# VectorE's gate product ahead of the four first inverses in the delta loop of a two-layer decoder kernel

## The chip, the cores and the metric

The kernel runs on one core of one Trainium2 chip (trn2). The metric is device time in microseconds (us) of one execution, the median of several runs. Engines are named as in the profile: PE is TensorE, DVE is VectorE, ACT is ScalarE, POOL is GpSimd, SP is SyncE; PEld is PE's weight load.

## The reference

Two decoder layers work on x of shape 64 x 64 x 128 (64 sequences of 64 tokens). Each layer is a self-attention, a cross-attention to ctx_1024 and a mixture of experts. The change lies in layer 1's self-attention, a gated delta rule with 8 heads of 64 channels. Cut to what matters:

```python
def step(carry, ins):
    s, mem = carry
    ...
    s = s * alpha[..., None]
    pred = jnp.einsum('bhk,bhkv->bhv', kt, s)
    s = s + (beta * kt)[..., None] * (vt - pred)[:, :, None, :]
    out = jnp.einsum('bhk,bhkv->bhv', qt, s)
    return ((s, mem), out)
...
y = y * jax.lax.rsqrt(jnp.mean(y * y, axis=-1, keepdims=True) + EPS) * head_norm_w
gate = jax.nn.sigmoid(jax.nn.silu(x @ Wu1 + bu1) @ Wu2 + bu2)
y = x + y @ Wo * gate
z = _rms(y, ff_norm_w)
y = y + jax.nn.silu(z @ Wff1) * (z @ Wff3) @ Wff2
```

The expression `y @ Wo * gate` is what the kernel calls the gated output: a product of the gate and the output projection.

## The kernel before, in words

The kernel is a row of stages with a barrier between them: attentions, the first mixture, `delta_front`, `delta`, `gated`, the second mixture. `delta` (from line 1995) treats the 64 sequences in 8 groups of 8, 512 tokens each. The recurrence over time is replaced by matrices of 64 x 64 for each sequence and head, of which a triangular one has to be inverted. Its parts:

- **Levels.** `diag` (L2218) and `products` (L2231) on PE multiply scaled keys with keys and queries, level by level (0 to 5), four head pairs `hp` each. `masked` on DVE (`copy_predicated`, L2684 and L2695) takes the results out of PSUM; between the levels DVE scales keys and queries (`scale_first` L2702, `scale` L2717 and L2719) and POOL scales the other side (L2610, L2611). PE has two pairs of banks for this, so the products of head pairs 2 and 3 wait until the masked copies of 0 and 1 have emptied theirs (`pair_free`, L2203).
- **Inverse.** `first_inverse` on DVE (L2721) makes the first approximation for a head pair: an add (L2725) and a transpose (L2728). Then come five rounds of `ax` (L2246, L2255) and `xw` (L2277) on PE, with copies by ACT. `ax(it, 1)` waits for the first inverse.
- **Front of the next group** (`front`): projections k and q (L2130, four each), the decays `al` (L2136), norms, `bk`, `bq`, `ct`, `bt`. POOL squares k and q (L2626).
- **Tail of the group before** (`tail`): norm of the output, the output projection `t_wo` on PE (L2169; matmuls at L2175), the product with the gate `t_gated` on DVE (L2751; instruction at L2757), `t_y` with the residual and its moments, `t_z`, and the feed-forward part.

The three run as a software pipeline: iteration `it` (from -2 on PE, -1 on DVE, up to 8) does the core of group `it`, the front of group `it + 1` and the tail of group `it - 1`. The order of each engine is written out by hand in its own block, as lists of calls under `if core`, `if front` and `if tail`. Each engine works off its own list in order; semaphores tie the lists together.

All of front and tail share two PSUM banks, `J`. The list `FILLS` (L1999) says in which order they are filled, alternately; `fill` on PE waits until the use two places back has been read:

```python
has("k", it + 1, 0, 1, 2, 3)
has("wo", it - 1)
has("q", it + 1, 0, 1, 2, 3)
```

So the second q projection goes to the bank of the output projection, and PE waits there for `wo_rd`, which `t_gated` on DVE sets. `t_gated` itself waits for `wo_ps` (the projection is complete), for the gate's load and for `x_y2` of the group before.

PE's order around the place is: products of level 0 with the k projections in between, `t_wo`, products of level 1 for head pairs 0 and 1, q projections 0 and 1, products of level 1 for head pairs 2 and 3, q projections 2 and 3, two of the `al`, `ax(it, 1)`.

Of the kernel before, what the change touches and what calls it, by code (L numbers as in the profile page):

```python
# [26 lines left out]
HDP = HD // 2  # L27
# [32 lines left out]
def build(nc, x, ctxT, ctx_tok, small, const, cmask, cmaskT, lmask, sel, norm_sel, w_self, w_cross, w_moe0, w_delta, w_moe1, b2, out,):  # L60
    with ExitStack() as top:
# [1933 lines left out]
        def delta():  # L1995
# [35 lines left out]
            def body(ctx, s, block):  # L2031
# [643 lines left out]
                def _(dve):  # L2675
                    link = link_of(dve, s["dve"])

                    def masked(g, stage_, hp):
                        n = 28 * g + 4 * stage_ + hp
                        l = stage_ - 1  # L2680
                        dve.wait_ge(s["products"], n + 1)
                        if stage_ == 0:
                            for eo in range(2):
                                last = dve.copy_predicated(AP[:, hp, eo, :, 1, :], lmu[:, LV, :].unsqueeze(1).to_broadcast([128, 4, 64]),  # L2684
                                                           PAIR[hp % 2][eo][:, 0:256].rearrange("p (b n) -> p b n", n=64))
                        else:
                            c = 1 << l
                            if l == 0:
                                dve.wait_ge(s["reset"], g + 1)
                            if l >= 2:  # L2690
                                dve.wait_ge(s["w_ps"], 20 * g + HDP * (l - 2) + hp + 1)
                            m_ = lmu[:, l, :].rearrange("p (m two c) -> p m two c", two=2, c=c)[:, :, 1, :]
                            m_ = m_.unsqueeze(1).to_broadcast([128, 8, 32 // c, c])
                            for eo in range(2):
                                last = dve.copy_predicated(second(AP[:, hp, eo, :, :, :].rearrange("p b i n -> p (b i) n"), c), m_,  # L2695
                                                           PAIR[hp % 2][eo][:, :].rearrange("p (u m c) -> p u m c", u=16, c=c)[:, 0:8, :, :])
                        last.then_inc(s["masked"], 1)

                    def scale_first(g, hp):
                        dve.wait_ge(s["products"], 28 * g + hp + 1)  # L2700
                        both = kq[:, g % 2, :, hp, :]
                        dve.tensor_tensor(both, both, al[:, g % 2, hp:hp + 1, :].to_broadcast([128, 2, T]), ALU.mult)\  # L2702
                            .then_inc(s["scaled_kq"], 1)
# [17 lines left out]
                    def first_inverse(g, hp):  # L2721
                        if g >= 1:
                            dve.wait_ge(s["y_ps"], 4 * (g - 1) + hp + 1)
                        dve.wait_ge(s["masked"], 28 * g + 4 + hp + 1)
                        link(dve.tensor_tensor(XT[:, hp, :].rearrange("p (u n) -> p u n", n=64),  # L2725
                                               AP[:, hp, :, :, 0, :].rearrange("p e b n -> p (e b) n"),
                                               eye2[:, :].unsqueeze(1).to_broadcast([128, 8, 64]), ALU.add))
                        dve.transpose(X[:, hp, :], XT[:, hp, :]).then_inc(s["x_t"], 1)  # L2728
# [17 lines left out]
                    def o_normed(g, j):  # L2746
                        dve.wait_ge(s["o_rstd"], HDP * g + j + 1)
                        dve.scalar_tensor_tensor(oT[:, j, :], oT[:, j, :], half_w[:, j:j + 1], nb[:, j % 2, :], ALU.mult, ALU.mult)\
                            .then_inc(s["o_normed"], 1)
# [25 lines left out]
                    def t_z(g):  # L2775
                        dve.wait_ge(s["y_rstd"], g + 1)
                        for i in range(4):
                            last = dve.tensor_scalar(zt[:, i, :], y2[:, i, :], yr[:, i:i + 1], None, ALU.mult)
                        last.then_inc(s["z_out"], 1)
# [55 lines left out]
                    for it in range(-1, NG + 1):  # L2835
                        core, front, tail = 0 <= it < NG, 0 <= it + 1 < NG, it >= 1
                        if core:
                            for hp in range(HDP):
                                masked(it, 0, hp)
                                scale_first(it, hp)  # L2840
                        if tail:
                            for j in range(HDP):
                                o_normed(it - 1, j)
                        if core:
                            for hp in range(HDP):
                                masked(it, 1, hp)
                                scale(it, 0, hp)
                            for hp in range(HDP):
                                first_inverse(it, hp)
                        if tail:  # L2850
                            t_gated(it - 1)
                        if core:
                            for hp in range(HDP):
                                masked(it, 2, hp)
                                scale(it, 1, hp)
                        if tail:
                            t_y(it - 1)
                        if front:
                            f_al(it + 1, 0)
                            f_al(it + 1, 1)  # L2860
                        if core:
                            for hp in range(HDP):
                                masked(it, 3, hp)
                                scale(it, 2, hp)
                        if front:
                            f_al(it + 1, 2)
                        if tail:
                            t_z(it - 1)
                        if core:
                            for hp in range(HDP):  # L2870
                                turned(it, 1, hp)
                        if front:
                            f_al(it + 1, 3)
                        if core:
                            for hp in range(HDP):
                                masked(it, 4, hp)
                                scale(it, 3, hp)
                            for hp in range(HDP):
                                turned(it, 2, hp)
                        drive = core and it + 2 < NG  # L2880
                        if drive:
                            membrane(it + 2, 0, 26)
                        if tail:
                            t_hidden(it - 1, 0)
                        if core:
                            for hp in range(HDP):
                                masked(it, 5, hp)
                                scale(it, 4, hp)
                            for hp in range(HDP):
                                turned(it, 3, hp)  # L2890
                        if tail:
                            t_hidden(it - 1, 1)
                        if front:
                            f_bc("bk", it + 1)
                        if drive:
                            membrane(it + 2, 26, 40)
                        if tail:
                            t_hidden(it - 1, 2)
                        if core:
                            for hp in range(HDP):  # L2900
                                masked(it, 6, hp)
                            for hp in range(HDP):
                                turned(it, 4, hp)
                        if tail:
                            t_hidden(it - 1, 3)
                        if front:
                            f_bc("bq", it + 1)
                        if drive:
                            membrane(it + 2, 40, 50)
                        if front:  # L2910
                            f_ct(it + 1, 0)
                        if drive:
                            membrane(it + 2, 50, 57)
                        if tail:
                            t_out(it - 1)
                        if drive:
                            membrane(it + 2, 57, S)
                        if front:
                            f_ct(it + 1, 1)
                            f_ct(it + 1, 2)  # L2920
                            f_ct(it + 1, 3)
# [465 lines left out]
```

## Time and profile before

| | |
|---|---|
| three runs | 2841.78, 2841.57 and 2834.48 us, median 2841.57 |
| profiled execution, its own time | 2848.45 us |
| its span | 2846.6 us |
| mean granted TensorE clock | 0.845 |
| delta loop, core of groups 0 to 7 | from about 1127 to 2351 us of the span |

The span is the time from the first to the last instruction of the profiled execution. PE was busy for 2355.5 us of it, DVE for 1685.5, ACT for 973.6 and POOL for 729.1. Times in the rows are microseconds from the span's start, durations in us, except where ns is said. A row of the timeline gives start, duration, engine, line, operation, output and inputs, count, and in brackets the idle time of the engine before it and who ended it; a row with xN holds N instructions in sequence. An fp32 matmul appears as two passes, each counted. Successive instructions of an engine overlap by some hundredths of a us.

### The profile page before, as it was taken

How to read it: one execution, taken by the hardware profiler on the slowest of the kernel's cores; microseconds unless marked ns; L12 is line 12 of the kernel's file. 1: busy time of each engine (PE TensorE's matmuls, PEld its weight loads, DVE VectorE, ACT ScalarE, POOL GpSimd, SP SyncE). 2: the span in 40 equal slices, each digit the busy share in tenths (PEclk: the TensorE clock that was granted, in tenths of full speed). 3: DMA queues.
4: the chain of work that ended last, by engine and by line, in shares of the span. 5: the costliest groups of instructions: out<-in, count | busy, mean ns of one | idle time of the engine just before them, and what ended most of it. 6: DMA issues, size and time to landing. Idle time of an engine off the chain costs nothing. (4 is left out here: it accounts for less than half of the span.)

```text
span 2846.6 us, 74252 instructions
## 1 busy us (share of the span) xinstructions
PE 2355.5 (83%) x31207; PEld 1651.3 (58%) x31207; DVE 1685.5 (59%) x4470; ACT 973.6 (34%) x1918; POOL 729.1 (26%) x850
## 2 busy tenths in 40 slices
PE   7899998999769568888989898989989787866775
PEld 4666666666657333555656555656656666546553
DVE  4555555554463474868677776868573733368444
ACT  3443434343213253343333334343333341320222
POOL 0110101010017541414231413314141310110774
PEclk9998979998659687989998999999998896555786
DMA  4000000000021230000000000000000002000114
GB/s 153 9 9 1 9 9 5 2 1 1 1 77 51 53 148 30 3 20 6 6 21 2 25 2 20 6 21 6 2 6 2 6 3 90 3 13 19 52 52 119
DMA packets 42507, 75.82 MB, mean 27 GB/s; under 512 B 5988, under 2 KB 27244, under 8 KB 39620
## 3 DMA queue, kind: packets, MB, share of 16 engines
q1 hardware_dynamic: 35140, 56.63, 5.8%
q0 software_dynamic: 7040, 14.43, 1.8%
q8 instruction: 253, 4.15, 0.6%
q14 instruction: 74, 0.61, 0.1%
HBM read 46.73 MB, written 24.31 MB: 25 GB/s over the span
## 5 line engine op out<-in xcount | busy, mean ns | idle before, releaser
L2610 POOL TENSOR_TENSOR delta_scaled_beta_k<-delta_scaled_beta_k,delta_decays 128x256 f32<-128x256 f32 x160 | 124.0, 775 | 420.8 <-DVE weights_sb L2717 242.2
L2695 DVE COPY_PREDICATED delta_neg_a_and_p_t<-delta_level_int,bank 128x256 f32<-128x256 uint8 x384 | 179.2, 537 | 69.2 <-PE bank L2231 68.8
L2255 PEld LDWEIGHTS bank<-delta_inverse,delta_neg_a_and_p_t 64*64 64x64 f32 x5120 | 191.7, 155 | 48.0 <-issue 47.6
L2255 PE MATMUL bank<-delta_inverse,delta_neg_a_and_p_t 64*64 64x64 f32 x5120 | 215.3, 243 | 0.8 <-ACT delta_inverse L2466 0.8
L2460 ACT ACTIVATE delta_two_less_ax<-bank 128x512 f32<-128x512 f32 x160 | 94.8, 597 | 262.9 <-PE bank L2255 262.8
L2231 PE MATMUL bank<-weights_sb,delta_scaled_beta_k 64*64 64x64 f32 x6144 | 127.5, 226 | 47.1 <-DVE delta_neg_a_and_p_t L2695 41.0
L683 POOL TENSOR_TENSOR attn_probs<-attn_probs,attn_row_sum 128x512 f32<-128x512 f32 x64 | 65.3, 1042 | 392.8 <-DVE attn_row_sum L766 392.8
L303 PE MATMUL bank<-attn_z_self_t,weights_sb 128*128 128x256 f32 x512 | 149.1, 442 | 16.4 <-DVE attn_cross_values L741 11.9
L2231 PEld LDWEIGHTS bank<-weights_sb,delta_scaled_beta_k 64*64 64x64 f32 x6144 | 109.2, 138 | 83.2 <-DVE delta_neg_a_and_p_t L2695 57.9
L312 PE MATMUL bank<-attn_w_value_out,attn_z_self_t 128*64 128x512 f32 x512 | 144.0, 688 | 2.0 <-DVE attn_z_value_out L706 1.4
L2277 PE MATMUL bank<-delta_two_less_ax,delta_inverse_t 64*64 64x64 f32 x4096 | 133.6, 218 | 5.0 <-issue 4.6
L750 DVE TENSOR_REDUCE attn_row_max<-bank 128x8 f32<-128x512 f32 x128 | 82.5, 686 | 88.1 <-PE bank L392 58.3
L303 PEld LDWEIGHTS bank<-attn_z_self_t,weights_sb 128*128 128x128 f32 x512 | 105.4, 217 | 45.5 <-issue 21.7
L2277 PEld LDWEIGHTS bank<-delta_two_less_ax,delta_inverse_t 64*64 64x64 f32 x4096 | 126.9, 135 | 6.3 <-issue 6.1
L2466 ACT ACTIVATE delta_inverse<-bank 128x512 f32<-128x512 f32 x128 | 76.4, 597 | 136.0 <-PE bank L2277 136.0
L574 ACT ACTIVATE attn_z_value_out<-bank 128x512 f32<-128x512 f32 x96 | 57.0, 594 | 164.9 <-PE bank L312 164.9
L2626 POOL TENSOR_TENSOR delta_kq_squared<-weights_sb 128x512 f32<-128x512 f32 x64 | 70.8, 1135 | 114.0 <-PE bank L2142 111.4
L2719 DVE TENSOR_TENSOR weights_sb<-weights_sb,delta_decays 128x512 f32<-128x512 f32 x128 | 97.9, 765 | 0.0
L1392 POOL DMA_INDIRECT moe_z_sorted<-z_rows,moe_take_row x71 | 68.7, 967 | 112.6 <-DVE moe_take_row L1684 91.3
L2130 PE MATMUL bank<-group_conv_out,weights_sb 128*128 128x512 f32 x128 | 79.4, 738 | 19.9 <-DVE weights_sb L2757 12.5
L392 PEld LDWEIGHTS bank<-attn_cross_keys,attn_cross_queries 32*128 32x128 f32 x1024 | 74.3, 225 | 30.5 <-issue 30.4
L1543 ACT ACTIVATE moe_hidden<-moe_pre_gelu 128x256 f32<-128x256 f32 x71 | 29.6, 416 | 180.1 <-DVE moe_pre_gelu L1705 180.1
(525 smaller groups left out, 5375.7 us busy)
## 6 DMA issues: line engine op xcount, KB each, us to landing
delta_drives<-front_drive SPq DMA_DIRECT2D x7, 1024.0 KB, 3.9
weights_sb<-in_w_moe_dram SPq DMA_DIRECT2D x1, 4352.0 KB, 15.1
z_rows<-moe_z_all SPq DMA_DIRECT2D x16, 256.0 KB, 2.3
delta_odd_spikes<-delta_drives SPq DMA_DIRECT2D x4, 1024.0 KB, 4.9
weights_sb<-moe_outs SPq DMA_DIRECT2D x8, 512.0 KB, 7.2
weights_sb<-delta_drives SPq DMA_DIRECT2D x3, 1024.0 KB, 4.8
weights_sb<-in_w_delta_dram SPq DMA_DIRECT2D x1, 2816.0 KB, 10.1
weights_sb<-in_ctx_tok_dram SPq DMA_DIRECT2D x8, 264.0 KB, 6.2
```

The source lines that it names most:

```text
L303: last = pe.matmul(out_[:, i * 256:(i + 1) * 256], wA[:, 0 if kind == "q" else 1, m * 128:(m + 1) * 128], zA[:, g % 2, :], start=True, sto ...
L312: last = pe.matmul(out_[64 * hh:64 * hh + 64, :], zA[:, g % 2, 64 * b:64 * b + 64], vo[:, hh, 512 * half:512 * half + 512], start=True, st ...
L750: dve.tensor_reduce(mx[:, o % 2, h, :], ps[h], AX, ALU.max).then_inc(s["max"], 1)
L2130: pe.matmul(out_[:, :], wD[:, 1 if kind == "k" else 0, j * 128:(j + 1) * 128], h[:, g % 3, :], start=True, stop=True).then_inc(s[kind + "_ ...
L2231: last = pe.matmul(two[eo][rows(sg), b4 * 64:b4 * 64 + 64], kr[r, hp, t], second(kq[r, g % 2, :, hp, t], c), start=b < 2, stop=True, skip_ ...
L2255: last = pe.matmul(out_[rows(sg), u], AP[rows(sg), hp, eo, b4, 0, :], X[rows(sg), hp, u], start=False, stop=True, skip_group_check=True)
L2277: last = pe.matmul(out_[rows(sg), u], lhsT, rhs, start=b == 0, stop=True, skip_group_check=True)
L2460: act.activation(W[:, hp, :], bank[4 + hp % 2][:, :], ACT.Copy).then_inc(s["w"], 1)
L2466: act.activation(X[:, hp, :], bank[4 + hp % 2][:, :], ACT.Copy).then_inc(s["x"], 1)
L2610: pool.tensor_tensor(r_[:, :, 0, :], r_[:, :, 0, :], a_[:, :, 1, 0:1].to_broadcast([128, T // (2 * c), c]), ALU.mult)
L2695: last = dve.copy_predicated(second(AP[:, hp, eo, :, :, :].rearrange("p b i n -> p (b i) n"), c), m_, PAIR[hp % 2][eo][:, :].rearrange("p ...
L2719: dve.tensor_tensor(v, v, f.unsqueeze(1).to_broadcast([128, 2, m, c]), ALU.mult).then_inc(s["scaled_kq"], 1)
```

## The change

In the DVE list the call of `t_gated(it - 1)` moves from behind the four calls of `first_inverse(it, hp)` to ahead of them:

```diff
                             for hp in range(HDP):
                                 masked(it, 1, hp)
                                 scale(it, 0, hp)
+                        if tail:
+                            t_gated(it - 1)
+                        if core:
                             for hp in range(HDP):
                                 first_inverse(it, hp)
-                        if tail:
-                            t_gated(it - 1)
-                        if core:
                             for hp in range(HDP):
                                 masked(it, 2, hp)
                                 scale(it, 1, hp)
```

The order of DVE in iteration 1, between the scaling of level 0 (L2717) and the masked copies of level 2 (L2695); the other iterations up to 7 read alike. The pieces are of the difference, with + for the changed kernel:

```order
 L2695 COPY_PREDICATED delta_neg_a_and_p_t<-delta_level_int,bank 128x256 x2
 L2717 TENSOR_TENSOR weights_sb<-weights_sb,delta_decays 128x2x256
+L2757 SCALAR_TENSOR_TENSOR weights_sb<-delta_gate,bank 128x512
 L2725 TENSOR_TENSOR delta_inverse_t<-delta_neg_a_and_p_t,delta_two_eye 128x512
 L2728 STREAM_TRANSPOSE delta_inverse<-delta_inverse_t 128x512
```

```order
 L2725 TENSOR_TENSOR delta_inverse_t<-delta_neg_a_and_p_t,delta_two_eye 128x512
 L2728 STREAM_TRANSPOSE delta_inverse<-delta_inverse_t 128x512
-L2757 SCALAR_TENSOR_TENSOR weights_sb<-delta_gate,bank 128x512
 L2695 COPY_PREDICATED delta_neg_a_and_p_t<-delta_level_int,bank 128x128x2 x2
 L2719 TENSOR_TENSOR weights_sb<-weights_sb,delta_decays 128x2x128x2
```

The gate product (L2757) passes eight instructions, four adds and four transposes. Nothing else moves on DVE.

The order of PE in iteration 1, from the output projection (L2175) to the first AX group (L2246, L2255), is the same in both kernels. L2231 are the products, L2130 the q projections, L2136 the decays:

```order
L2175 MATMUL bank<-weights_sb,delta_two_less_ax 128x128 x16
L2231 MATMUL bank<-weights_sb,delta_scaled_beta_k 64x64 x32
L2130 MATMUL bank<-group_conv_out,weights_sb 128x512 x2
L2231 MATMUL bank<-weights_sb,delta_scaled_beta_k 64x64 x32
L2130 MATMUL bank<-group_conv_out,weights_sb 128x512 x2
L2136 MATMUL bank<-delta_alpha_hidden,weights_sb 128x512 x2
L2246 MATMUL bank<-delta_two_eye_bf,ident_bf 128x512
L2255 MATMUL bank<-delta_inverse,delta_neg_a_and_p_t 64x64 x16
```

Of the first pair of L2130 the second one waits for the gate product on DVE; the L2231 behind the pair wait for the masked copies of level 2 on DVE. The orders of ACT, POOL and SP are the same in both kernels too.

## Rows read from the trace of the kernel before

**Rows 1.** The page, busy time and share of the span of each engine.
```profile
PE 2355.5 (83%) x31207; PEld 1651.3 (58%) x31207; DVE 1685.5 (59%) x4470; ACT 973.6 (34%) x1918; POOL 729.1 (26%) x850
```
**Rows 2.** Line 2757: duration ns min/median/max, starts; who waited (us, times).
```profile
L2757 DVE SCALAR_TENSOR_TENSOR weights_sb<-delta_gate,bank x8: 649/649/687, 1298.9 to 2351.6; 128x512 f32<-128x512 f32 x8
...
  PE bank L2130: 12.5, 6
```
**Rows 3.** Timeline of DVE in iteration 3: start, us, what, [idle before].
```profile
1610.62 0.68 DVE L2725 TENSOR_TENSOR delta_inverse_t<-delta_neg_a_and_p_t,delta_two_eye 128x512 f32<-128x512 f32 x1
...
1613.29 1.35 DVE L2725 TENSOR_TENSOR delta_inverse_t<-delta_neg_a_and_p_t,delta_two_eye 128x512 f32<-128x512 f32 x1
...
1615.32 0.78 DVE L2725 TENSOR_TENSOR delta_inverse_t<-delta_neg_a_and_p_t,delta_two_eye 128x512 f32<-128x512 f32 x1
...
1616.76 0.65 DVE L2757 SCALAR_TENSOR_TENSOR weights_sb<-delta_gate,bank 128x512 f32<-128x512 f32 x1
1617.34 1.29 DVE L2695 COPY_PREDICATED delta_neg_a_and_p_t<-delta_level_int,bank 128x256 f32<-128x256 uint8 x2
```
**Rows 4.** Timeline of PE in iteration 3, projection to first AX group.
```profile
1609.75 3.73 PE L2175 MATMUL bank<-weights_sb,delta_two_less_ax 128*128 128x128 f32 x32
...
1617.47 1.12 PE L2130 MATMUL bank<-group_conv_out,weights_sb 128*128 128x512 f32 x2 [1.84 <-DVE weights_sb L2757]
1618.68 0.70 PE L2231 MATMUL bank<-weights_sb,delta_scaled_beta_k 64*64 64x64 f32 x32
1620.41 0.70 PE L2231 MATMUL bank<-weights_sb,delta_scaled_beta_k 64*64 64x64 f32 x32 [1.03 <-DVE delta_neg_a_and_p_t L2695]
...
1624.87 0.39 PE L2246 MATMUL bank<-delta_two_eye_bf,ident_bf 128*128 128x512 bf16 x1
```
**Rows 5.** Timelines of PE and DVE in iteration 8, where no inverses stand.
```profile
2346.14 5.44 PE L2175 MATMUL bank<-weights_sb,delta_two_less_ax 128*128 128x128 f32 x32 [2.32 <-DVE delta_two_less_ax L2748]
...
2351.61 0.69 DVE L2757 SCALAR_TENSOR_TENSOR weights_sb<-delta_gate,bank 128x512 f32<-128x512 f32 x1 [5.62 <-PE bank L2175]
```
**Rows 6.** Timelines: projection and first add in iterations 1, 2, 6 and 7.
```profile
1291.65 4.00 PE L2175 MATMUL bank<-weights_sb,delta_two_less_ax 128*128 128x128 f32 x32
1292.76 0.68 DVE L2725 TENSOR_TENSOR delta_inverse_t<-delta_neg_a_and_p_t,delta_two_eye 128x512 f32<-128x512 f32 x1
...
1449.92 3.83 PE L2175 MATMUL bank<-weights_sb,delta_two_less_ax 128*128 128x128 f32 x32
1452.44 0.68 DVE L2725 TENSOR_TENSOR delta_inverse_t<-delta_neg_a_and_p_t,delta_two_eye 128x512 f32<-128x512 f32 x1
...
2080.41 3.87 PE L2175 MATMUL bank<-weights_sb,delta_two_less_ax 128*128 128x128 f32 x32
2081.37 0.68 DVE L2725 TENSOR_TENSOR delta_inverse_t<-delta_neg_a_and_p_t,delta_two_eye 128x512 f32<-128x512 f32 x1
...
2234.08 5.54 PE L2175 MATMUL bank<-weights_sb,delta_two_less_ax 128*128 128x128 f32 x32
2238.01 0.68 DVE L2725 TENSOR_TENSOR delta_inverse_t<-delta_neg_a_and_p_t,delta_two_eye 128x512 f32<-128x512 f32 x1
```
**Rows 7.** PE in iterations 0 and 7; windows, PEclk is the clock granted.
```profile
1150.51 1.13 PE L2231 MATMUL bank<-weights_sb,delta_scaled_beta_k 64*64 64x64 f32 x32 [5.56 <-DVE delta_neg_a_and_p_t L2695]
...
1158.29 0.39 PE L2246 MATMUL bank<-delta_two_eye_bf,ident_bf 128*128 128x512 bf16 x1
...
2245.23 1.13 PE L2231 MATMUL bank<-weights_sb,delta_scaled_beta_k 64*64 64x64 f32 x32 [4.50 <-DVE delta_neg_a_and_p_t L2695]
...
core 0: us, PE busy (x) PEld busy (x) DVE busy (x) ACT busy (x) POOL busy (x), PEclk, DMA share, GB/s
1150.50:1158.30 7.80, 7.18 (x73) 3.74 (x73) 6.93 (x11) 1.19 (x2) 4.90 (x8) 0.67 0.01 2
1618.60:1624.90 6.30, 5.19 (x73) 2.50 (x73) 6.30 (x12) 1.79 (x3) 3.67 (x6) 1.00 0.01 3
```
**Rows 8.** Timeline of POOL in iteration 3: the squares of k.
```profile
1613.06 4.93 POOL L2626 TENSOR_TENSOR delta_kq_squared<-weights_sb 128x512 f32<-128x512 f32 x4
```

More of the change, by code:

```diff
@@ L2847, in _ @@
                                 scale(it, 0, hp)
-                            for hp in range(HDP):
-                                first_inverse(it, hp)
                         if tail:
@@ L2852, in _ @@
                         if core:
+                            for hp in range(HDP):
+                                first_inverse(it, hp)
                             for hp in range(HDP):
```

## Prediction

> **What bounds the kernel now.** I read the page's busy line first: PE is busy for 83% of the span and DVE for 59% [rows 1], but these are averages over six stages with different limits, and the change touches one place in the delta loop. So the place itself has to be read. The view of line 2757 shows the product that moves: eight of them, 0.65 us each, and six times PE sat idle behind it, 12.5 us in all [rows 2]. That is the wait at which the change is aimed: PE's second q projection (L2130) writes the bank from which this product reads.
>
> The timeline of DVE in iteration 3 [rows 3] shows four pairs of add and transpose (the first inverses) from 1610.62 to 1616.8, the product at 1616.76, and the masked copies of the next level at 1617.34. DVE has no idle time there: every row starts where the one before ends. The timeline of PE in the same stretch [rows 4] shows the output projection (L2175) from 1609.75 to 1613.48, and the second q projection at 1617.47, after 1.84 us of idle time that the product on DVE ended. The next products (L2231) start at 1618.68. They need the bank that the first masked copies empty, and those copies end at 1617.34 + 1.29 = 1618.63. The next 32 passes at 1620.41 had to wait 1.03 us for DVE as well. So two things end at the same moment, the q projection (1617.47 + 1.12 = 1618.59) and the masked copies (1618.63), and the second decides. **In this stretch DVE's own order is the path**, and PE's wait for the product lies beside it.
>
> **The change, part by part.** It adds and removes no instruction. On DVE the product moves ahead of eight instructions in iterations 1 to 7; iteration 0 has no product, and the one of iteration 8 has no inverses beside it. The queues of PE, ACT, POOL and SP stay as they are.
>
> *1. The wait that the product brings with it.* The product cannot run before the output projection is complete. Before, it stood behind the inverses and found the projection done in all seven iterations. Now DVE reaches it at the time at which the first add starts today, and everything behind it on DVE waits: the product, the inverses and the masked copies. From the end of the last projection pass to the product's start takes 0.03 us: in iteration 8, where DVE did wait, the projection ended at 2346.14 + 5.44 = 2351.58 and the product began at 2351.61 [rows 5]. In iteration 3 the wait is 1613.48 + 0.03 - 1610.62 = 2.89 us. Iterations 1 and 6, the first and the last of five such, give 1295.65 + 0.03 - 1292.76 = 2.92 and 2084.28 + 0.03 - 2081.37 = 2.94 [rows 6], and 4 and 5 lie between 2.86 and 2.90. Iteration 2 gives 1453.75 + 0.03 - 1452.44 = 1.34 and iteration 7 gives 2239.62 + 0.03 - 2238.01 = 1.64 [rows 6]. Sum: 2.92 + 1.34 + 2.89 + 2.90 + 2.86 + 2.94 + 1.64 = 17.5 us. The inverses take the same time whether the product stands before or behind them, so the masked copies come later by exactly this wait, and PE's products with them.
>
> *2. What PE gains.* The second q projection can start right behind the first. It does not bring the products forward, since they wait for the masked copies: 0. In iteration 2, where the q projection came later, the gain would be some tenths of a us, which the next term takes back.
>
> *3. What PE's longer idle time costs.* In iteration 3 the first q projection ended at 1617.47 - 1.84 = 1615.63; with the second right behind it PE is done at about 1616.7 and gets its products at 1618.68 + 2.89 = 1621.6. That is 4.9 us of nothing in one piece, against short waits today, and the same in iterations 1 to 6, since both ends count from the projection's end. The trace has two places like it. In iteration 7 PE stood still for 4.50 us before the same products, and their 32 passes took 1.13 us instead of 0.70 [rows 4, 7]: half the clock. In iteration 0 it stood still for 5.56 us, the passes took 1.13 us too, and the granted clock from there to the first AX group was 0.67, partly at 1.2 GHz; in iteration 3 it was 1.00 [rows 7]. The stretch took 1158.29 - 1150.51 = 7.78 us there, against 1624.87 - 1618.68 = 6.19 us in iteration 3 [rows 4, 7]. Behind the second group of products PE alone sets the pace there, so this is on the path: 1.59 us each. Low end 0 (the clock stays at 2.4 GHz, as in iteration 3), high end 3.8 (all that PE does from the second products' end, 1621.11, to 1624.87 at half the clock). I take the 1.59 of iteration 0, the nearest row, for iterations 1 to 6: 9.5 us. Iteration 7 has no q projection and already shows its long idle time; 0 there.
>
> *4. DVE beside POOL.* Of the four adds in iteration 3 two took 1.35 and 0.78 us where the others took 0.65 to 0.68 [rows 3], while POOL squared k from 1613.06 to 1617.99 [rows 8]. Behind the product the adds run from about 1614.1 to 1620.3, and POOL, which has DVE out of its way for 2.9 us, would start and end its squares nearly a us earlier. Two adds still fall beside them: 0 taken; bounds -5 and +5 over six iterations.
>
> The Trainium skill has a rule for this, in SBUF — State Buffer, section "SBUF: two separate sides": a VectorE instruction with two SBUF inputs and a GpSimd instruction exclude each other for their whole length. The adds have two such inputs, and the long ones agree with the rule. It speaks for the change as far as the adds leave POOL's stretch; that is rival D.
>
> *Sum.* 17.5 + 9.5 = 27.0 us. The profiled execution took 2848.45 us, so its own time becomes 2875.5. The median of the three runs is 2841.57, 6.9 us less, and the forecast goes by it: 2841.57 + 27.0 = 2868.6, say 2868 us.
>
> **Nothing behind takes the delay in**, as far as I can see: the masked copies feed the products, these POOL's and DVE's scalings, these the next level, and the membrane steps on DVE begin behind the transposes of level 2. Each waits for the one before, and there is no fixed time in the loop (a transfer, say) for which the late work would wait anyhow.
>
> **The rivals.**
> A, faster: the wait of PE for the product is the real bound and the inverses have slack. For it: the 12.5 us [rows 2], which would all go: 2829 us. Against it: the masked copies end 0.04 us behind the q projection [rows 3, 4]. It would decide only if the projection ended before DVE is ready, at 1610.62 in iteration 3, and it ends 2.86 us later. Chance 0.05.
> B, the wait alone: PE's clock holds, and term 3 is nothing: 2841.6 + 17.5 = 2859 us. For it: 4.9 us is less than iteration 0's 5.56. Against it: iteration 7's 4.50. Chance 0.20.
> C, more clock: a loop that is some 4 us longer in each iteration meets the slow clock in other places, and if the projection itself falls into one, as in iteration 7 where it took 5.54 us against 3.83 in iteration 2 [rows 6], the wait grows by up to 1.7 us in six iterations: 27.0 + 10 = 37 us, 2879 us. Chance 0.13.
> D, less contention: the adds leave POOL's squares and each iteration gets 0.70 + 0.13 us back, 5.0 in six: 27.0 - 5.0 = 22 us, 2864 us. This is the result that the skill's rule would give if the inverses got clear of POOL. Chance 0.12.
> E, nothing: a wait further on swallows the delay (PE's work of the next level is late for another reason). I find none, but the loop is long: 2842 us. Chance 0.06.
> My own case keeps 0.44.
>
> **How the numbers follow.** About 0.3% (8.5 us) is what a measurement of this kernel can tell from no change. B, C, D and my case are all slower by more: 0.89. E is the same: 0.06. A is faster: 0.05. The range reaches from 2852 (B with some of term 4's gain or part of the waits taken in) to 2884 (C with a little more) and leaves out A, E and a larger clock effect.
>
> **What would show it.** Right: before line 2757 DVE idles for seven pieces of 1.3 to 3 us that the projection (L2175) ends, some 17 us beside the 5.6 of iteration 8; the idle time of PE that the product ends is nearly gone, and in its place stands a single wait of 4.5 to 5 us for the masked copies in iterations 1 to 6; the granted clock behind it is below 1.00 and the stretch to the first AX group near 7.8 us. Step 1 is wrong if DVE does not wait there; step 3 if the stretch stays at 6.2 us; the whole if the iterations keep their 157 us although DVE waits.

## The result, and the profile after

The changed kernel took 2873.52 us (median of 10 runs) against 2842.75 us of the kernel before: ratio 1.0109, 95% interval 1.0081 to 1.0137, that is 31 us more. The forecast was 2868 us in a range of 2852 to 2884. The profiled execution took 2868.28 us, 2866.2 of it the span; against the span before that is only 19.6 us more, since the stages ahead of the delta loop happened to be 5.7 us shorter in it. The loop itself is compared by the windows view, from the first masked copies of iteration 0 to the gate product of iteration 8. The first fence is of the kernel before, the second of the changed one; the first column is the window, then its length, the busy time of the engines, and after POOL the granted clock:

```profile
1127.30:2351.60 1224.30, 1075.74 (x21064) 728.17 (x21064) 840.46 (x1936) 447.81 (x763) 345.25 (x428) 0.92 0.03 10
```

```profile
1121.60:2371.20 1249.60, 1087.34 (x21064) 735.64 (x21064) 838.73 (x1937) 447.95 (x763) 340.23 (x428) 0.91 0.03 10
1623.20:1631.30 8.10, 7.48 (x73) 3.78 (x73) 8.03 (x19) 1.20 (x2) 5.47 (x9) 0.65 0.06 7
```

The loop is 25.3 us longer with the same instructions. PE's busy time grew by 11.6 us for the same 21064 instructions, and the granted clock fell from 0.92 to 0.91. The last row is the stretch from the products to the first AX group in iteration 3: 8.1 us at a clock of 0.65, where [rows 7] had 6.3 us at 1.00.

The view of line 2757 in the changed kernel:

```profile
L2757 DVE SCALAR_TENSOR_TENSOR weights_sb<-delta_gate,bank x8: 686/689/690, 1291.0 to 2371.2; 128x512 f32<-128x512 f32 x8
its engine sat idle before it (us, times) until:
  PE bank L2175: 18.9, 8
who waited for it (us, times):
```

PE's wait for the product, 12.5 us in [rows 2], is gone. DVE's wait for the projection is there eight times; 3.99 us of the 18.9 belong to iteration 8, so 14.9 us are new.

The timeline of DVE in iteration 3 of the changed kernel answers to [rows 3]:

```profile
1611.84 1.07 DVE L2717 TENSOR_TENSOR weights_sb<-weights_sb,delta_decays 128x512 f32<-128x512 f32 x1
1615.74 0.69 DVE L2757 SCALAR_TENSOR_TENSOR weights_sb<-delta_gate,bank 128x512 f32<-128x512 f32 x1 [2.83 <-PE bank L2175]
1616.34 0.69 DVE L2725 TENSOR_TENSOR delta_inverse_t<-delta_neg_a_and_p_t,delta_two_eye 128x512 f32<-128x512 f32 x1
...
1617.70 0.78 DVE L2725 TENSOR_TENSOR delta_inverse_t<-delta_neg_a_and_p_t,delta_two_eye 128x512 f32<-128x512 f32 x1
...
1619.15 0.78 DVE L2725 TENSOR_TENSOR delta_inverse_t<-delta_neg_a_and_p_t,delta_two_eye 128x512 f32<-128x512 f32 x1
...
1620.59 0.65 DVE L2725 TENSOR_TENSOR delta_inverse_t<-delta_neg_a_and_p_t,delta_two_eye 128x512 f32<-128x512 f32 x1
...
1621.91 1.25 DVE L2695 COPY_PREDICATED delta_neg_a_and_p_t<-delta_level_int,bank 128x256 f32<-128x256 uint8 x2
```

And the timeline of PE in the same iteration answers to [rows 4]:

```profile
1611.97 3.73 PE L2175 MATMUL bank<-weights_sb,delta_two_less_ax 128*128 128x128 f32 x32
...
1616.72 1.98 PE L2130 MATMUL bank<-group_conv_out,weights_sb 128*128 128x512 f32 x4
1623.22 1.13 PE L2231 MATMUL bank<-weights_sb,delta_scaled_beta_k 64*64 64x64 f32 x32 [4.51 <-DVE delta_neg_a_and_p_t L2695]
1624.95 1.14 PE L2231 MATMUL bank<-weights_sb,delta_scaled_beta_k 64*64 64x64 f32 x32 [0.61 <-DVE delta_neg_a_and_p_t L2695]
1626.02 3.39 PE L2130 MATMUL bank<-group_conv_out,weights_sb 128*128 128x512 f32 x4
...
1631.25 0.39 PE L2246 MATMUL bank<-delta_two_eye_bf,ident_bf 128*128 128x512 bf16 x1
```

The last q projections of this stretch, which [rows 4] leave out, read so in the kernel before:

```profile
1621.04 1.98 PE L2130 MATMUL bank<-group_conv_out,weights_sb 128*128 128x512 f32 x4
```

The reader is to see three things. The two q projections now run in one piece (1.98 us, x4). Behind them PE waits 4.51 us for the masked copies, where it had waited 1.84 us, with the second q projection (1.12 us) between this wait and the products. And what follows runs at 1.2 GHz: the 32 passes of the products take 1.13 instead of 0.70 us, the q projections 3.39 instead of 1.98.

For a comparison of all kernels each iteration from 1 to 7 was cut in three by the timelines: from its first masked copies to those of level 2 on DVE ("copies"), from there to the start of the first AX group on PE ("stretch"), and from there to the next iteration ("rest"). Sums over seven iterations, in us, of one profiled execution each; E1 to E10 are the experiments below. "Rest" lies between 843.8 and 853.5 in the twelve kernels, though none changes anything there, so single microseconds of it say nothing:

| kernel | copies | stretch | rest | ratio to before, 95% interval |
|---|---|---|---|---|
| before | 181.7 | 49.6 | 847.0 | 1 |
| changed | 195.4 | 62.0 | 845.0 | 1.0109 (1.0081 to 1.0137) |
| E1 product behind two inverses | 180.3 | 63.4 | 845.9 | 1.0062 (1.0040 to 1.0084) |
| E2 behind one inverse | 189.1 | 62.9 | 849.5 | 1.0065 (1.0040 to 1.0090) |
| E3 changed, 3 matmuls in the gap | 193.9 | 63.3 | 851.5 | 1.0095 (1.0069 to 1.0121) |
| E4 changed, projection early | 189.3 | 63.2 | 847.0 | 1.0076 (1.0051 to 1.0101) |
| E5 copies between the inverses | 159.4 | 52.1 | 848.5 | 0.9947 (0.9927 to 0.9968) |
| E6 before, four more adds | 212.9 | 55.3 | 843.8 | 1.0114 (1.0088 to 1.0140) |
| E7 changed, 5 matmuls in the gap | 193.9 | 49.1 | 846.4 | 1.0058 (1.0037 to 1.0080) |
| E8 E1 with 3 matmuls in the gap | 181.3 | 48.7 | 844.9 | 1.0005 (0.9982 to 1.0027) |
| E9 E1 with the q projection held | 180.3 | 56.9 | 847.6 | 1.0021 (1.0002 to 1.0040) |
| E10 changed, q projection held | 194.3 | 65.1 | 853.5 | 1.0088 (1.0066 to 1.0109) |

Of the change's 25.3 us in the loop, 13.7 lie in "copies" (DVE's wait), 12.4 in "stretch" (PE's clock), -1.9 in "rest" and 1.1 in iteration 0, which the change does not touch.

### The profile page after: what moved, and what is told of

The parts are those of the page before. It is cut to its first block and busy times, and to the rows that moved or that the text cites. A ratio compares the mean times of both kernels' runs of the same rounds, so it can differ in the third digit from the quotient of the medians.

```text
span 2866.2 us, 74252 instructions
## 1 busy us (share of the span) xinstructions
PE 2367.3 (83%) x31207; PEld 1658.8 (58%) x31207; DVE 1684.0 (59%) x4470; ACT 974.3 (34%) x1918; POOL 723.3 (25%) x850
## 5 line engine op out<-in xcount | busy, mean ns | idle before, releaser
L2695 DVE COPY_PREDICATED delta_neg_a_and_p_t<-delta_level_int,bank 128x256 f32<-128x256 uint8 x384 | 179.0, 537 | 83.4 <-PE bank L2231 82.9
L2255 PEld LDWEIGHTS bank<-delta_inverse,delta_neg_a_and_p_t 64*64 64x64 f32 x5120 | 191.0, 155 | 48.1 <-issue 47.7
L2255 PE MATMUL bank<-delta_inverse,delta_neg_a_and_p_t 64*64 64x64 f32 x5120 | 214.7, 243 | 0.5 <-ACT delta_inverse L2466 0.5
L2231 PE MATMUL bank<-weights_sb,delta_scaled_beta_k 64*64 64x64 f32 x6144 | 133.1, 233 | 74.7 <-DVE delta_neg_a_and_p_t L2695 69.7
L2231 PEld LDWEIGHTS bank<-weights_sb,delta_scaled_beta_k 64*64 64x64 f32 x6144 | 114.2, 144 | 110.2 <-DVE delta_neg_a_and_p_t L2695 86.0
L2130 PE MATMUL bank<-group_conv_out,weights_sb 128*128 128x512 f32 x128 | 84.8, 793 | 7.3 <-ACT delta_beta L2433 5.6
L2449 ACT ACTIVATE weights_sb<-bank 128x512 f32<-128x512 f32 x64 | 38.0, 596 | 154.7 <-PE bank L2130 154.3
```

What stands on the lines that cost most here:

```text
L2130: pe.matmul(out_[:, :], wD[:, 1 if kind == "k" else 0, j * 128:(j + 1) * 128], h[:, g % 3, :], start=True, stop=True).then_inc(s[kind + "_ ...
L2231: last = pe.matmul(two[eo][rows(sg), b4 * 64:b4 * 64 + 64], kr[r, hp, t], second(kq[r, g % 2, :, hp, t], c), start=b < 2, stop=True, skip_ ...
L2255: last = pe.matmul(out_[rows(sg), u], AP[rows(sg), hp, eo, b4, 0, :], X[rows(sg), hp, u], start=False, stop=True, skip_group_check=True)
```

## The experiments

The added work of E3, E6, E7 and E8 writes where a later instruction overwrites it. E1, E2, E3 and E6 ran beside the kernel before at 2849.23 us, E4, E5, E7 and E8 beside 2840.93, E9 and E10 beside 2846.34. The expectations in us count from about 2843 or 2849, so the ratios are what to compare. The diffs are cut: lines that only repeat `if core:` are left out.

**E1: the product behind two of the four inverses.** It takes DVE's wait away and keeps the early q projection.

```diff
-for hp in range(HDP):
+for hp in range(2):
     first_inverse(it, hp)
 if tail:
     t_gated(it - 1)
+for hp in range(2, HDP):
+    first_inverse(it, hp)
```

> The gate product stands behind two of the four first inverses. Theory (DVE's wait for the projection is the cost): DVE reaches the product at 1295.5 in iteration 1 (third add's start 1295.42) against 1295.68, so the wait is at most 0.25 us per iteration, under 1 us in all; PE gets its q projection some 3 us earlier and is kept by the masked copies all the same: the time of before, 2843 us within 5, and PE's wait for the product gone from the view of L2757. Rival A (PE's wait for the product is the bound): about 12 us faster than before, 2831 us. Rival X (the product in front of any inverse costs, by a late AX): between before and the changed kernel, near 2858 us.

2864.96 us, ratio 1.0062: the theory and rival A missed. Rival X has the size (15 us expected, 0.62% is 18), but E8 below keeps this order of DVE and costs nothing, so its mechanism is not the cause. My theory held for DVE, whose wait was 0.2 and 0.14 us in two iterations and nothing in the others; the copies even came 0.57 us earlier than before in iterations 1, 3, 4 and 5, where the four adds took 2.88 us in sum instead of 3.46 beside POOL, and 0.43 us later in 2 and 6. But the loop was 11.7 us longer. The PE timeline in iteration 3 of this kernel shows where:

```profile
1610.88 2.16 PE L2130 MATMUL bank<-group_conv_out,weights_sb 128*128 128x512 f32 x4
1615.99 1.14 PE L2231 MATMUL bank<-weights_sb,delta_scaled_beta_k 64*64 64x64 f32 x32 [2.95 <-DVE delta_neg_a_and_p_t L2695]
1617.73 1.13 PE L2231 MATMUL bank<-weights_sb,delta_scaled_beta_k 64*64 64x64 f32 x32 [0.61 <-DVE delta_neg_a_and_p_t L2695]
1618.79 3.78 PE L2130 MATMUL bank<-group_conv_out,weights_sb 128*128 128x512 f32 x4
...
1624.44 0.39 PE L2246 MATMUL bank<-delta_two_eye_bf,ident_bf 128*128 128x512 bf16 x1
```

PE's products start 0.61 us earlier within the iteration than in [rows 4] (26.81 us after its first masked copies, against 27.42). But the idle time ahead of them is one piece of 2.95 us, where 1.84 us stood with a q projection behind them, and the clock falls: 1.13 us for the 32 passes, 3.78 for the q projections. (A part of the longer piece is that the projection ended earlier in this iteration; in iterations 2 and 6, where it ended late as before, the piece is 2.53 and 2.58 us, and the clock falls as well.) So a second theory: **the q projection pulled forward leaves PE one longer wait right ahead of the products, the clock falls, and this costs some 2 us per iteration with or without DVE's wait.** The expectations below call this "joining PE's two waits into one"; the rows are plainer: the q projection no longer stands between the wait and the products, and the second wait stays (1.03 us before, 0.61 here).

**E2: the product behind one inverse.** The diff is that of E1 with 1 for 2.

> The product stands behind one inverse. Theory: the wait is what is left of it after one pair of add and transpose (1.35 us): about 1.5 us in the iterations with a late projection (1, 3, 5, 6), 0 to 0.2 in the others, 6 to 8 us in all, and some clock where PE's idle time grows: 2851 to 2860 us, 2854 likeliest. Rival X: nearly the changed kernel's 2873 us.

2870.86 us, ratio 1.0065, above my range. The rival, the time of the changed kernel, fits in us but not by the ratio: 1.0109 lies outside 1.0040 to 1.0090. The wait came out as expected: 13.4 us in the view of the product's line, 5.6 of them in iteration 8, and the copies 7.4 us later in sum. The clock took 13.3 us more ("stretch"), and that I had not counted. It is as large as in E1 and in the changed kernel. The idle times in one piece are 3.4 to 4.1 us here, 2.5 to 2.95 in E1 and 4.5 to 5.2 in the changed kernel: the price hardly depends on the length.

**E3 and E7: the changed kernel with work for PE in the gap.** Three fp32 matmuls of 128x512 in E3, five in E7, into a bank that the next AX overwrites:

```diff
 f_kq("q", it + 1, 0, 1)
+if core and tail:
+    pe.wait_ge(s["u"], 4 * (it - 1) + 3)
+    for _ in range(3):
+        pe.matmul(bank[4][:, :], IDENT, h[:, it % 3, :], start=True, stop=True)
```

> The changed kernel, with three fp32 matmuls of 128x512 on PE behind the second q projection, into a bank that the next AX overwrites: about 3.4 us of work in the 4.5 to 5.2 us idle time; the output stays the reference's. Theory (the slower clock behind the idle time costs 12.4 us in seven iterations): granted clock 1.00 between the masked copies and the first AX group, that stretch back from 9.2-10.3 us to 7.5, DVE's wait for the projection (14.9 us) untouched: 2873.5 - 12.4 = 2861 us. Rival (the late masked copies cost by another way, the clock is a by-product): the stretch stays above 9 us, 2873 us.

E3 took 2874.17 us, ratio 1.0095: missed, the stretch stayed at 63.3 us. The matmuls ran faster than I had reckoned (2.74 us in all) and left a gap. The PE timeline in its iteration 3 (L2343 are the added matmuls):

```profile
1603.87 2.74 PE L2343 MATMUL bank<-group_conv_out,const_sb 128*128 128x512 f32 x6
1609.20 0.70 PE L2231 MATMUL bank<-weights_sb,delta_scaled_beta_k 64*64 64x64 f32 x32 [2.60 <-DVE delta_neg_a_and_p_t L2699]
1610.95 1.14 PE L2231 MATMUL bank<-weights_sb,delta_scaled_beta_k 64*64 64x64 f32 x32 [1.05 <-DVE delta_neg_a_and_p_t L2699]
```

The first 32 passes still ran at 2.4 GHz, the next at 1.2. By itself E3 leaves both readings open: either 2.6 us is still too long, or the clock is not the cause. E7 fills the gap.

> The changed kernel with five such matmuls instead of the three that left 1.9 to 2.6 us of idle time: 4.6 us of work in 4.5 to 5.2 us. Theory 2: clock 1.00, the stretch near 7.5 us, so that only DVE's wait is left of the change: masked copies later by 13.7 us in seven iterations, ratio 1.004 to 1.006, about 2863 us beside 2849. Rival as above: the stretch above 9 us, ratio 1.009 to 1.011.

2854.78 us, ratio 1.0058, as theory 2 expected. The stretch is 7.50 us in each of iterations 1 to 6. PE timeline in iteration 1 of E7, and the windows row of the stretch (clock 1.00):

```profile
1294.66 4.46 PE L2343 MATMUL bank<-group_conv_out,const_sb 128*128 128x512 f32 x10
1299.34 0.70 PE L2231 MATMUL bank<-weights_sb,delta_scaled_beta_k 64*64 64x64 f32 x32 [0.22 <-DVE delta_neg_a_and_p_t L2699]
...
1305.53 0.39 PE L2246 MATMUL bank<-delta_two_eye_bf,ident_bf 128*128 128x512 bf16 x1
```

```profile
1299.30:1305.50 6.20, 5.13 (x72) 2.46 (x72) 6.20 (x11) 1.20 (x2) 3.66 (x6) 1.00 0.01 3
```

DVE's wait is nearly as large (17.6 us in eight, against 18.9) and the copies come 12.2 us later than before, so E7 is the wait alone: 0.58%. With useless work added the kernel became faster than the changed one; the two differ in the added matmuls, and with them in the gap and the clock. The Trainium skill, TensorE: Matmul & The Clock Gate, section "What's actually happening", says that the slow clock is the default and activity lifts it; E7 agrees, with 1.00 where the changed kernel had 0.65.

**E8: E1 with the same three matmuls.** Both parts of the cost away.

> The product behind two inverses, and three fp32 matmuls of 128x512 on PE behind the second q projection, into a bank that the next AX overwrites (2.7 us of work in a 2.9 us idle time). Theory 2 (pulling the q projection forward joins PE's two waits into one piece, the clock falls to 1.2 GHz behind it, and this alone costs 2 to 2.5 us per iteration): granted clock 1.00 behind it, the stretch from the masked copies to the first AX group back from 9.5-10.3 us to 7.5 us, and since DVE has no wait and reaches the copies 0.57 us earlier than in the kernel before, the loop is no longer than before or some 3 us shorter: ratio 0.997 to 1.001, 2840 to 2850 us beside 2849. Rival (the stretch is longer because DVE and POOL collide otherwise or ACT is late): the stretch stays above 9 us and the ratio at 1.006.

2841.21 us, ratio 1.0005, as theory 2 expected. PE timeline in iteration 2 of E8:

```profile
1444.58 2.74 PE L2343 MATMUL bank<-group_conv_out,const_sb 128*128 128x512 f32 x6
1447.70 0.70 PE L2231 MATMUL bank<-weights_sb,delta_scaled_beta_k 64*64 64x64 f32 x32 [0.38 <-DVE delta_neg_a_and_p_t L2699]
...
1453.89 0.39 PE L2246 MATMUL bank<-delta_two_eye_bf,ident_bf 128*128 128x512 bf16 x1
```

With E1, E7 and the changed kernel this makes a table of two by two: neither cost 1.0005, the wait alone 1.0058, the clock alone 1.0062, both 1.0109. They add up within the intervals.

**E4: the changed kernel with the output projection earlier on PE**, ahead of k projections 2 and 3, and the bank list to match.

```diff
-has("k", it + 1, 0, 1, 2, 3)
+has("k", it + 1, 0, 1)
 has("wo", it - 1)
+has("k", it + 1, 2, 3)
...
 products(it, 0, 2, 3)
-f_kq("k", it + 1, 2, 3)
 t_wo(it - 1)
+f_kq("k", it + 1, 2, 3)
```

> The changed kernel, and on PE the output projection ahead of k projections 2 and 3 (with the bank list to match), some 2 to 3.6 us earlier. Theory 2: DVE finds the projection done, its wait under 0.3 us per iteration; PE still waits in one piece of 2.5 to 3.5 us for the masked copies, and the clock falls as with the product behind two inverses: ratio 1.003 to 1.007, 2858 to 2868 us beside 2849. If the wait of DVE were all of the change's cost: ratio 1.000. If the early product costs in itself: 1.009 or more.

2862.65 us, ratio 1.0076, just above the 1.003 to 1.007 that I expected. Of DVE's wait a third is left, not nothing: 10.4 us in five, 5.6 of them in iteration 8, the rest 1.05 to 1.57 us in four iterations. In the other three DVE did not wait, and the stretch was 8.96 to 11.53 us all the same. So the clock's price is there without the wait, in another order than E1's.

**E6: the kernel before with four more adds on DVE.** The delay without the swap:

```diff
+if tail:
+    dve.wait_ge(s["y_ps"], 4 * (it - 1) + 1)
+    dve.wait_ge(s["masked"], 28 * it + 5)
+    for _ in range(4):
+        link(dve.tensor_tensor(XT[:, 0, :]..., AP[:, 0, :, :, 0, :]..., eye2[:, :]..., ALU.add))
 for hp in range(HDP):
     first_inverse(it, hp)
```

> The kernel before with its order kept and four more adds of 128x512 on DVE ahead of the first inverses in iterations 1 to 7 (their result is overwritten): 4 x 0.7 us, about the wait. Theory (only the delay of what stands behind counts, not what DVE does in it): 7 x 2.8 = 19.6 us, and the clock by some 9 to 12 us since PE then idles 4.5 us in one piece as well: about 2873 us, range 2865 to 2880. Rival (the swap costs by its order, for instance by the early q projections or their copies): the adds cost their 19.6 us or less, 2850 to 2862 us.

2883.87 us, ratio 1.0114: 32 us, the expected sum by other terms. The DVE timeline in iteration 3 of this kernel shows the four adds:

```profile
1623.96 4.39 DVE L2852 TENSOR_TENSOR delta_inverse_t<-delta_neg_a_and_p_t,delta_two_eye 128x512 f32<-128x512 f32 x4
```

They took 1.10 us each, not 0.7, beside POOL. So the copies came 31.2 us later in sum, and the stretch grew by 5.7 us only, half of what I had put there: the masked copies of both head pairs were nearly done when the slow q projection ended, so part of PE's slow work lay beside DVE's. It shows that a delay of the inverses at this place is paid in full. And it bears on the second theory: in iterations 1 to 6 PE stood still for 6.4 to 8.0 us in one piece, longer than in any other kernel here, and the stretch grew by only 0.7 to 1.2 us in each, since the q projection stood behind the gap and took the slow clock. The kernel before has one such place, in iteration 2:

```profile
1459.28 1.94 PE L2130 MATMUL bank<-group_conv_out,weights_sb 128*128 128x512 f32 x2 [3.38 <-DVE weights_sb L2757]
```

PE idled for 3.38 us, the q projection took 1.94 instead of 1.12 us, and the stretch was 7.81 us against 7.53. By these rows what is paid is not the slow clock as such, but the slow passes that DVE's copies do not cover.

**E9 and E10: PE's second q projection held back.** E9 is E1 with a wait for the fourth transpose, E10 the changed kernel with a wait for the third:

```diff
-f_kq("q", it + 1, 0, 1)
+f_kq("q", it + 1, 0)
+if core and tail:
+    pe.wait_ge(s["x_t"], 20 * it + 4)
+f_kq("q", it + 1, 1)
```

> The product behind two inverses as in the first experiment, and PE's second q projection made to wait for the fourth transpose of the first inverses, about when the kernel before released it. No work is added; PE's idle time is the same in sum, but in two pieces of 1.5 to 2 and about 1 us instead of one of 2.5 to 2.95. Theory 2: the clock stays at 1.00, the stretch from the masked copies to the first AX group is 7.5 to 7.8 us instead of 9.5 to 10.3, loop about as with the three matmuls in the gap (1220.8 us), ratio 0.998 to 1.002. Rival (it is the sum of idle time around the place that counts, or the extra matmuls helped by another way): the stretch stays above 9 us, ratio 1.004 to 1.008.

2851.20 us, ratio 1.0021, between the two expectations and just above mine. The hold split the gap worse than planned: in four iterations it is one piece of 2.81 us with at most 0.55 behind, in iterations 1 and 6 pieces of 2.2 to 2.3 and about 1. The stretch was 7.5 to 7.9 us in iterations 1, 4 and 5 and 9.7 to 10.1 in 2, 3 and 6. Four windows rows of E9: iterations 1 and 3 from the products to the first AX group, then iteration 4 in two parts, from the second q projection to the end of the products and from there to the first AX group:

```profile
1291.70:1297.90 6.20, 5.16 (x73) 2.47 (x73) 6.20 (x11) 1.75 (x3) 3.67 (x6) 1.00 0.01 3
1610.40:1618.80 8.40, 7.85 (x73) 3.73 (x72) 8.30 (x20) 1.79 (x3) 5.74 (x9) 0.61 0.06 18
1770.00:1773.90 3.90, 3.67 (x66) 2.17 (x66) 3.90 (x7) 0.60 (x1) 2.54 (x5) 0.56 0.02 4
1774.00:1777.80 3.80, 3.80 (x12) 1.33 (x8) 3.80 (x7) 1.19 (x2) 2.46 (x5) 1.00 0.00 0
```

Within one execution, the same instructions took 6.2 us at 1.00 and 8.4 us at 0.61. No work was added here, so it is not the matmuls of E7 and E8 that helped by another way. But "one piece or two" is not the whole rule: iterations with the same gap of 2.81 us came out differently. All four show slow passes. In 4 and 5 they lie early: the second q projection took 1.68 and 1.76 us instead of 1.12, and the clock was back for the next q projections (1.98 us). In 2 and 3 they lie later: 1.41 and 1.32 us, and the next q projections took 3.72 and 3.77. The same slow clock is nearly free where it lies beside DVE's copies (stretch 7.9 us), and costs some 2 us where it lies behind them (9.7). Why it came at different times is open.

> The changed kernel with the second q projection made to wait for the third transpose, so that the 4.5 to 5.2 us piece becomes two of about 2 to 2.6 us. Theory 2: pieces of 1.9 to 2.6 us right ahead of the products were already enough for the slow clock when three matmuls stood in the gap, so it helps in some iterations at most: the stretch 7.5 to 10 us, ratio 1.006 to 1.011, DVE's wait untouched. If any split is enough: the stretch at 7.5 us in all and ratio 1.005.

2873.50 us, ratio 1.0088: as theory 2 expected, no help, though the pieces came out longer than planned. They were 2.9 to 3.4 us and 0.55 to 1.4, and the stretch stayed at 9.3 to 11.5 us in iterations 1 to 6.

**E5: the masked copies between the inverses.** What decides in [rows 3, 4] is when the copies of head pairs 0 and 1 empty PE's banks, so they go ahead of the last two inverses, which PE needs later:

```diff
-for hp in range(HDP):
+for hp in range(2):
     first_inverse(it, hp)
 if tail:
     t_gated(it - 1)
-for hp in range(HDP):
+for hp in range(2):
     masked(it, 2, hp)
     scale(it, 1, hp)
+for hp in range(2, HDP):
+    first_inverse(it, hp)
+for hp in range(2, HDP):
+    masked(it, 2, hp)
+    scale(it, 1, hp)
```

> From the kernel before: two inverses, the product, masked copies and scalings of level 2 for head pairs 0 and 1, inverses 2 and 3, then the copies of head pairs 2 and 3. Theory 2: PE's products of level 1 no longer wait for the last two inverses, start at about 1298.9 instead of 1300.8 in iteration 1 with no idle time ahead of them, and the clock stays at 1.00: 1.5 to 2.5 us less per iteration, 12 to 20 us in eight: ratio 0.993 to 0.996, 2829 to 2837 us beside 2849. Rival (AX then waits for the third and fourth inverse and their copies, since DVE is full): ratio 0.998 to 1.002.

2829.25 us, ratio 0.9947 (0.9927 to 0.9968), as theory 2 expected: faster than both kernels, 15 us below the kernel before. PE timeline in iteration 3 of E5:

```profile
1615.28 1.17 PE L2231 MATMUL bank<-weights_sb,delta_scaled_beta_k 64*64 64x64 f32 x64
1616.38 2.16 PE L2130 MATMUL bank<-group_conv_out,weights_sb 128*128 128x512 f32 x4
1618.63 0.71 PE L2231 MATMUL bank<-weights_sb,delta_scaled_beta_k 64*64 64x64 f32 x32
1620.35 0.70 PE L2231 MATMUL bank<-weights_sb,delta_scaled_beta_k 64*64 64x64 f32 x32 [1.01 <-DVE delta_neg_a_and_p_t L2695]
...
1624.81 0.39 PE L2246 MATMUL bank<-delta_two_eye_bf,ident_bf 128*128 128x512 bf16 x1
```

No idle time stands behind the q projections, and the first 32 passes run at 2.4 GHz. Here the early q projection does no harm, since the work behind it is ready: copies and stretch together are 19.8 us shorter than before in seven iterations.

## Why the prediction was right, and where it was not

- **Step 1, DVE's wait.** Right in kind, a little large: 17.5 us forecast, 14.9 measured. The iterations with a late projection waited 2.78 to 2.85 us, as forecast less some hundredths; but iteration 4 waited 1.24 instead of 2.90, iteration 7 1.14 instead of 1.64. In iteration 4 the late start had come from the k projections ahead of it, 3.65 us before and 1.98 in this execution; where the slow clock falls on them differs between the profiled executions. In iteration 7 the projection itself was shorter, 5.12 us against 5.54.
- **Step 2, the q projection pulled forward, priced at 0.** This step failed. It has a price of its own: E1 and E4 show the slow clock in iterations in which DVE does not wait at all, and E8 shows that E1's 0.6% is that clock. I had looked for a gain only and asked whether the products start earlier; I had not asked what PE does between the projection and them. In the changed kernel it need not be the only cause: with the second q projection held back there (E10), in pieces of 2.9 to 3.4 and 0.55 to 1.4 us, the stretch stayed slow.
- **Step 3, the clock.** Forecast 9.5 us for iterations 1 to 6, measured 12.4: the direction and the stretch are right, and the cause is half right. I tied the price to a wait of 4.9 us and compared with idle times of 4.50 and 5.56 us [rows 7]; 2.5 to 2.95 us were enough in E1. The idle times of before were not all short either: iteration 2 had 3.38 us, paid with 0.28 us only, because a q projection stood behind it. Rival B, the wait without the clock, is what E7 had to add work for.
- **Step 4, DVE beside POOL, taken as 0.** In iteration 3 the four adds took 0.69, 0.78, 0.78 and 0.65 us, 2.90 in sum against 3.46 before (0.68, 0.65, 1.35 and 0.78), so about half a us came back per iteration with a wait near 2.8. That is part of rival D. In iterations 2 and 4, where DVE waited 1.27 and 1.24 us, the adds took 3.55 and 3.59 us in sum and nothing came back; over all seven the waits are 14.9 us and the copies come 13.7 us later. By the Trainium skill, SBUF — State Buffer, section "SBUF: two separate sides", an add with two SBUF inputs and a POOL instruction that reads SBUF need the same pair of ports, and the one that starts first has it for its whole length while the other waits. The trace agrees: the adds did not get clear of POOL's squares, but met later ones, and in iteration 3 the four squares took 1.04, 1.04, 1.50 and 1.48 us, the last two being those that began while an add ran.
- **Nothing takes the delay in** held: "rest" changed by -1.9 us of 847.
- **The sum** of 27.0 us stands against 25.3 in the loop of the profiled execution and 31 us by the ratio. A too large wait and a too small clock term made up for each other in part, so the total is better than its terms. Rival C's mechanism (the projection itself in the slow clock in more iterations) did not show.

Open is what exactly decides whether and when the clock falls behind a gap of 2.2 to 2.9 us: E9 shows a gap of 2.22 us without it, one of 2.28 us with it, and slow passes early or late behind the same gap of 2.81 us. Not open is why the copies came 0.5 us late in those iterations of E4 in which DVE did not wait: its four adds took 1.02, 1.35, 0.78 and 0.78 us there, 3.93 in sum against 3.46 before. The product in front moved them into more of POOL's work, so step 4 can also go the other way.

## What to carry to other kernels

Before moving an instruction that waits for another engine ahead of work that does not, compare the times at which the engine reaches it and the awaited work ends; the difference is paid by everything behind it on its queue. Releasing an engine earlier is worth nothing where its next step waits for something else, and on PE it can cost, since it moves work out of a gap, the clock may fall behind the longer gap, and the slow passes then lie where nothing covers them. The better question is which instruction on the busy engine the other one waits for, and that one goes first: E5 did this with the same instructions and gained 0.5%.

## What the runs showed of the hardware

The same 32 passes of 64x64 took 0.70 us at 2.4 GHz and 1.13 us at 1.2 GHz, and a gap of less than 3 us on PE was followed by the slow clock in most iterations (E1: six of six; E9: five of six, and in three of these the stretch was over 2 us longer). With the products right behind the gap the stretch took 9.2 to 10.3 us, whether the gap was 2.5 us long (E1) or 5.2 (changed kernel), against 7.5 us at 2.4 GHz (E7, E8). With a q projection between gap and products it took 7.8 us behind 3.38 us of idle time (before, iteration 2) and 8.2 to 8.7 behind 6.4 to 8.0 (E6), but 9.7 in two iterations of E9 behind 2.81 us, and 9.3 to 11.5 in E10, where a second wait of 0.55 to 1.4 us followed the q projection. Five useless fp32 matmuls in such a gap made the kernel faster by 0.5% (E7 at 1.0058 against the changed kernel's 1.0109).
